# A gated cross-attention block: extra products of a slot placed ahead of the value products and read in the same slot

**Profile.** How to read it: one execution, slowest core, us unless ns; L and a number is a source line. 1 busy time by engine, 2 the same in 40 slices (tenths; PEclk the granted TensorE clock), 3 DMA queues, 4 the chain that set the end, 5 groups by cost and what they waited for, 6 DMA issues and landing times.

```text
span 250.9 us, 4099 instructions
## 1 busy us (share of the span) xinstructions
PE 164.7 (66%) x1403; PEld 73.3 (29%) x1403; DVE 148.3 (59%) x336; ACT 119.0 (47%) x168; POOL 101.4 (40%) x190
## 2 busy tenths in 40 slices
PE   2533558849678578775769878756975759773513
PEld 1300232314342322342325233422341315251311
DVE  5529817746786656858693547675677562526130
ACT  2330027978378845534566434453455555631301
POOL 4489625514155802613289023502250260445340
PEclk9999995797999977979995558995699997967575
DMA  5555696980006341000525210000000000000000
GB/s 164 106 167 110 178 258 182 252 168 0 5 13 76 93 123 44 3 3 1 65 45 150 66 44 21 3 3 3 21 5 1 5 25 3 21 0 21 0 22 21
DMA packets 18936, 15.61 MB, mean 62 GB/s; under 512 B 2226, under 2 KB 18628, under 8 KB 18916
## 3 DMA queue, kind: packets, MB, share of 16 engines
q1 hardware_dynamic: 17472, 14.63, 24.2%
q10 hardware_dynamic: 1444, 0.72, 1.0%
HBM read 5.65 MB, written 1.05 MB: 27 GB/s over the span
## 4 chain that ended last, share of the span: by engine, by line
PE 32%; DVE 29%; SPq 13%; issue 10%; DMA 5%; ACT 4%; POOL 4%; POOLq 1%; ACTq 0%; DVEq 0%
DVE nmx L769 15%; SPq L260 8%; PE ps_exp L973 5%; PE ps_max L965 5%; PE ps_max L1043 4%; PE ps_max L1061 4%; DMA rows<-negm 4%; PE ps_max L1005 4%; PE ps_pv L994 3%; DVE hs L831 3%; DVE hb L826 3%; PE ps_exp L1051 2%; DVE x_sb L838 1%; DMA probs<-in_mask_Bx1x_fk 1%; ACT probs L611 1%
## 5 line engine op out<-in xcount | busy, mean ns | idle before, releaser
L769 DVE TENSOR_REDUCE nmx<-ps_max 128x2 f32<-128x512 f32 x128 | 82.2, 685 | 63.7 <-PE ps_max L965 63.7
L611 ACT ACTIVATE probs<-ps_exp 128x1024 f32<-128x1024 f32 x64 | 64.8, 1015 | 43.7 <-PE ps_exp L973 43.5
L994 PE MATMUL ps_pv<-probs,v_aug 128*32 128x256 f32 x512 | 46.9, 443 | 7.0 <-ACT yT L645 3.2
L965 PE MATMUL ps_max<-rows 64*128 64x256 bf16 x256 | 30.2, 320 | 15.7 <-DVE nmx L769 7.3
L973 PE MATMUL ps_exp<-rows 64*128 64x256 bf16 x256 | 28.9, 310 | 6.7 <-DMA rows<-negm 5.7
L353 POOL TENSOR_SCALAR rstd<-mv 128x1 f32<-128x1 f32 (+1 forms) x13 | 3.2, 244 | 64.4 <-DVE mv L817 50.5
L965 PEld LDWEIGHTS ps_max<-rows 64*128 64x128 bf16 x256 | 12.5, 106 | 26.4 <-DVE nmx L769 9.6
L1043 PE MATMUL ps_max<-w1T,yT 128*128 128x512 bf16 x32 | 13.4, 518 | 10.0 <-DVE x_sb L812 5.2
L600 ACT ACTIVATE negm<-ps_pv 32x256 bf16<-32x256 bf16 x16 | 5.9, 369 | 29.1 <-PE ps_pv L1025 29.1
L826 DVE SCALAR_TENSOR_TENSOR hb<-hb,ps_max 128x512 f32<-128x512 f32 x16 | 10.9, 678 | 13.9 <-ACT hb L653 13.9
L994 PEld LDWEIGHTS ps_pv<-probs,v_aug 128*32 128x32 f32 x512 | 11.1, 115 | 24.4 <-issue 17.0
(11 more groups left out here) (125 smaller groups left out, 240.4 us busy)
## 6 DMA issues: line engine op xcount, KB each, us to landing
rows<-parts SPq DMA_DIRECT2D x36, 128.0 KB, 2.4
w_nat<-in_L_ffn_W SPq DMA_DIRECT2D x8, 256.0 KB, 4.9
rows<-parts SPq DMA_DIRECT2D x21, 64.0 KB, 2.1
out<-x_sb SPq DMA_DIRECT2D x8, 128.0 KB, 1.7
mask_b<-in_mask_Bx1x_fk SPq DMA_DIRECT2D x1, 768.0 KB, 4.8
rows<-aug_m SPq DMA_DIRECT2D x6, 128.0 KB, 5.0
rows<-aug_s SPq DMA_DIRECT2D x6, 128.0 KB, 4.8
x_sb<-in_x SPq DMA_DIRECT2D x1, 512.0 KB, 5.3
```

The source lines that it names most:

```text
L611: nc.scalar.activation(probs[:, s % PROBS, :], ps_exp[:, exp_at[("exp", s)] % 2, :], ACT.Exp).then_inc(S["exp_done"], 1)
L769: nc.vector.tensor_reduce(nmx[:, b % 2, :, u // UQ * U + hh * UQ + u % UQ], ps_max[:, at % VEC, :].rearrange("t (c s) -> t c s", c=DC), AX ...
L965: ins = nc.tensor.matmul(bank[:, c * T:(c + 1) * T], at_rows(0, b, h)[:, c * 128:(c + 1) * 128], at_rows(1, b, h), start=True, stop=True)
L994: ins = nc.tensor.matmul(ps_pv[32 * j:32 * j + 32, 0:T], v_aug[:, b // 2 % 2, v0:v0 + 32], probs[:, g % PROBS, o:o + T], start=(half == 0 ...
```

**Old kernel.**

- median of 3 executions: 251.2 us (250.31 to 253.68)
- the profiled execution: its own time, its span: 253.48 us, 250.9 us
- PE (matmul) busy: 164.7 us, 66%
- DVE busy: 148.3 us, 59%
- ACT busy: 119.0 us, 47%
- POOL busy: 101.4 us, 40%
- row maxima (L769), 128 of them: 82.2 us busy, 63.7 us of idle time before them
- mean granted TensorE clock, 75 to 110 us, 110 to 150 us: 0.88, 0.76
- chain that ended last: PE, DVE: 32%, 29%

**Task.**

```
q = Wq @ layernorm(x) + bq;  k = Wk @ ctx + bk;  v = Wv @ ctx + bv
dot  = einsum('bhdt,bhds->bhts', q, k) / sqrt(8)          # T = S = 256
dot  = mask * dot - (1 - mask) * 1e6
amap = softmax(dot, axis=-1) * mask
x = x + tanh(g_xattn) * einsum('bhts,bhds->bhdt', amap, v)

h = silu(bitlinear(layernorm(x), W1))      # 256 -> 1024
x = x + tanh(g_ffn) * bitlinear(h, W2)     # 1024 -> 256
# bitlinear(x, w): x rounded to 8 bits by the maximum of its row, w to {-1, 0, 1} by its mean
```

**Modification.** The tables move VectorE's and GpSimd's reading of the extra products one slot earlier: the same slot as the product. On TensorE the products that use `ps_max` (`w_total`, `v`, `att`, `back`, `up0`, `up1`, `down`) move ahead of the value products of their slot; those that use `ps_exp` or `ps_pv` (turned weights, `k`, `q`, `shift`, `y_turn`, `h_turn`) stay behind them. ScalarE's list is as it was. The maxima of h and of y and the quantisation on GpSimd also move one slot earlier.

```diff
-        DVE_ENTRY = {"nm0": 3 - AHEAD, "nm1": 7 - AHEAD, "att": 11, "back": 13, "y_max": 15, "silu0": 20, "silu1": 22,
-                     "h_max0": 23, "h_max1": 24, "down": 31}
-        POOL_ENTRY = {"y": 13, "y_quant": 15, "h_quant": 24}
+        DVE_ENTRY = {"nm0": 3 - AHEAD, "nm1": 7 - AHEAD, "att": 10, "back": 12, "y_max": 14, "silu0": 19, "silu1": 21,
+                     "h_max0": 22, "h_max1": 23, "down": 30}
+        POOL_ENTRY = {"y": 12, "y_quant": 14, "h_quant": 23}
...
-        V_PE, V_DVE = -7, -6
+        V_AT = -7
...
-        W_DVE = {"w_total": 6}
+        W_DVE = {"w_total": 5}
...
-        def of_v(at, first, s):
-            return [("v", p) for p in range(PAIRS) if s == (2 * U * p + at if p else first)]
+        def of_v(s):
+            return [("v", p) for p in range(PAIRS) if s == (2 * U * p + V_AT if p else -1)]
...
                     for c in range(DC):
                         max_scores(to_max[0], s + AHEAD, 0, c)
                         max_scores(to_max[1], s + AHEAD, 1, c)
+
+                for what, i in pe_events(s):
+                    if what == "w_total":
+                        weight_totals()
+                    if what == "v":
+                        project(what, i, take_vec(("v", i))).then_inc(S["vec_full"], 1)
+                    if what == "att":
+                        gather_heads(i)
+                    if what == "back":
+                        turn_back(i)
+                    if what in ("up0", "up1"):
+                        up(i, int(what[-1]))
+                    if what == "down":
+                        down(i)
                 if 2 <= s < SLOTS + 2:
                     attend(s // 2 - 1, s % 2)
                 for what, i in pe_events(s):
-                    if what == "w_total":
-                        weight_totals()
                     if what in ("w_turn1", "w_turn2"):
                         turn_weights(int(what[-1]) - 1)
                     if what in ("k", "q"):
                         project(what, i, take_exp((what, i))[:, 0:512]).then_inc(S["exp_full"], 1)
-                    if what == "v":
-                        project(what, i, take_vec(("v", i))).then_inc(S["vec_full"], 1)
                     if what in ("shift0", "shift1"):
                         turn_shift(i, int(what[-1]))
-                    if what == "att":
-                        gather_heads(i)
-                    if what == "back":
-                        turn_back(i)
                     if what == "y_turn":
                         turn_y(i)
-                    if what in ("up0", "up1"):
-                        up(i, int(what[-1]))
                     if what == "h_turn":
                         turn_h(i)
-                    if what == "down":
-                        down(i)
```

More of the change, by code:

```diff
@@ L175, in of_weights @@
             return [(w, 0) for w, at in table.items() if s == at]
-        def of_v(at, first, s):
-            return [("v", p) for p in range(PAIRS) if s == (2 * U * p + at if p else first)]
+        def of_v(s):
+            return [("v", p) for p in range(PAIRS) if s == (2 * U * p + V_AT if p else -1)]
         def pe_events(s):
-            return of_weights(s) + of_pair(PE_PAIR, s) + of_v(V_PE, -1, s) + of_entry(PE_ENTRY, s)
+            return of_weights(s) + of_pair(PE_PAIR, s) + of_v(s) + of_entry(PE_ENTRY, s)
         def dve_events(s):
-            return of_entry(DVE_ENTRY, s) + of_weights(s, W_DVE) + of_v(V_DVE, 0, s) + of_pair(DVE_PAIR, s)
+            return of_entry(DVE_ENTRY, s) + of_weights(s, W_DVE) + of_v(s) + of_pair(DVE_PAIR, s)
         def act_events(s):
@@ L189, in pool_events @@
         def pool_events(s):
-            return of_weights(s) + of_entry(POOL_ENTRY, s) + of_v(V_DVE, 0, s) + of_pair(POOL_PAIR, s)
+            return of_weights(s) + of_entry(POOL_ENTRY, s) + of_v(s) + of_pair(POOL_PAIR, s)
         MIX = ("h_turn",)
```

**Outcome.** Faster: a run takes 8.0% less time than it did.

| | before | changed |
|---|---|---|
| median | 252.25 us (250.31 to 253.68, 4 runs) | 232.19 us (231.52 to 237.53, 4 runs) |
| ratio | | 0.9201, 95% interval 0.9107 to 0.9295 |
| span of the profiled execution | 250.9 us | 235.4 us |
| mean granted TensorE clock in it | 0.838 | 0.852 |
| PE, DVE busy | 164.7, 148.3 us | 157.4, 148.6 us |

The change made the kernel 20 us faster, where 6 us were forecast. Single executions of a kernel can fall into a slower state, which the ratios leave out, and the profiled execution of the changed kernel was such a one, of 237.53 us (the other three: 231.5 to 232.6 us at clocks of 0.864 to 0.891), so its rows explain 15.5 of the 20 us.

What follows compares the result with a forecast made beforehand. VectorE and TensorE taking turns over a bank was held to bound the kernel: about 7 us an entry, less 4.7 of new waits and TensorE's own work, left 1 us for six entries: 251.2 - 6 = 245.5 us, rounded; range 238.5 to 255.

Steps and rivals of the forecast that it cites:

- two engines take turns over a bank: Before the row maxima: VectorE idles 40.4 us between 75 and 215 us, about 7 us for each of eight entries.
- the bank was to be free when TensorE comes to it: At the extra product: its bank is free, and VectorE reads it during value products and next scores; no separate size.
- the new wait: Silu waiting for ScalarE's tanh: 3.1 us idle in up0's slot, an estimated 1.6 in up1's, 4.7 us together.
- TensorE's own row of work: Gathering, scores and values on TensorE eat more of the 7 us, leaving 1 us for each of six steady entries.
- The strongest way to the other side: Silu0 and silu1 delay following maxima and the next bank, about 1 us an entry net: 257.5 us; slower by over 2%: 0.17.

**Why the prediction was right in its mechanism and wrong in its size.**

**Main cause.** The 20 us come from VectorE reading an extra product in the slot in which TensorE makes it. With only the tables changed that set VectorE's and GpSimd's slots, and TensorE's order as before, the kernel took 231.99 us against 253.36, ratio 0.907, as much as the whole change (0.920) gives; with TensorE's order changed alone it took 283.75 us, 30 us more. The old tables left the bank of an extra product unread behind the next slot's two maxima, so that TensorE's next product, scores, and VectorE's next maxima came one after another. With the whole change, VectorE's idle time before the maxima went from 63.7 to 28.0 us.

**Right: what bound the kernel, and what the change removes.** The prediction said that two engines take turns over a bank, and that VectorE stands idle for it, about 7 us an entry. In five entries of the steady stretch (from 78.76 to 200.52 us before, from 80.18 to 185.25 after) the waits before the maxima fell from 39.1 to 3.0 us, 7.2 an entry. One part did not hold: the bank was to be free when TensorE comes to it. TensorE still waits for silu before it turns the heads back, 8.2 us in five times, 6.1 before. What went is VectorE's wait behind that, since the scores for the next maxima are made earlier.

**Right in place, too large: the new wait.** The prediction had silu wait for ScalarE, whose tanh stands behind the copy of the turned h: 3.1 us in the slot of the first half of the feed-forward product and 1.6 in that of the second, 4.7 an entry. The wait is there, but it measured 14.2 us in the five entries, 2.8 an entry (the smallest pair 0.51 and 0.50, the largest 2.10 and 1.45 us), where the kernel before had none. The sum took value products and the turn of h from a stretch at half clock, 1.08 and 0.97 us; in the changed kernel's slot at 151 us they are 0.64 and 0.62. That takes 0.8 off the 3.1, an estimated 2.3, and 2.10 was measured. A wait that the prediction did not name, for the gathered heads, came to 3.8 us in the five entries, 0.8 each.

**Wrong: the step from the terms to the price.** 7 less 4.7 leaves 2.3 us an entry. The forecast then cut this to 1 us for "TensorE's own row of work", which no row showed to be a limit, and counted six entries: 6 us (251.2 less 6 is 245.2, not 245.5). Measured, 7.2 less 2.8 less 0.8 is 3.6 us an entry, and the five entries took 121.8 us before and 105.1 after, 3.3 us less each. So two terms failed: the new wait was put 1.9 us too high, and the discount of 1.3 us had no row behind it. The five entries gained 16.7 us and the first two lost 2.0; the rest of the way from the profiles' 15.5 us to the medians' 20 lies in executions that were not traced. In the trace with the tables alone, an execution of 230.23 us, the five entries took 102.5 us, 3.8 us less each than before.

**Why TensorE's own work did not eat the gain.** In the old schedule the turn back and the scores lay in series with VectorE's readings, so every us of them counted, and counted more at the lower clock. In the kernel before, the step from the end of silu to the start of the next maxima took 1.07 us where its rows are at full clock (115.45 to 116.52 us) and 1.74 us at half clock:

```profile
140.62 0.68 DVE L826 SCALAR_TENSOR_TENSOR hb<-hb,ps_max 128x512 f32<-128x512 f32 x1
...
141.35 0.69 PE L1013 MATMUL ps_max<-ident,attT 128*128 128x128 f32 x2 [0.97 <-DVE hb L826]
...
141.97 0.61 PE L973 MATMUL ps_exp<-rows 64*128 64x256 bf16 x4
...
142.37 0.64 PE L965 MATMUL ps_max<-rows 64*128 64x256 bf16 x4
...
143.04 1.29 DVE L769 TENSOR_REDUCE nmx<-ps_max 128x2 f32<-128x512 f32 x2 [1.03 <-PE ps_max L965]
```

In the new schedule the step is 0: the maxima follow silu at once. TensorE was busy for 79.2 of the 105.1 us of the five entries, so its row of work left room. With the second value product of each head cut from 256 to 32 columns, which leaves out part of the value sums, both kernels were granted less clock; the old schedule took 15 us more (253.4 to 268.1, clock about 0.73), the new one 2 (232.2 to 234.3, clock about 0.80).

**The clock's part.** In the entries that gained nearly 5 us, the kernel before also had the lower clock, so part of the 20 us may be clock. At like mean clocks most of it stays. The kernel before took 251.4 and 254.1 us at 0.865 and 0.868, the changed one 232.6 at 0.864: 18.8 and 21.5 us apart. With three products made twice, one execution of the kernel before took 264.7 us at 0.899, and the changed one 248.4 to 248.9 at 0.896 to 0.903: 16 us apart. A line through the kernel before's 20 executions beside the experiments (0.806 to 0.877) falls by about 0.7 us for each 0.01 of clock, and by 0.3 without the four longest; carried on to 0.884, the changed kernel's clock, it gives 251 to 252 us, so that 2 us or so would be clock. This is an estimate. But a mean over the kernel hides where the clock is low. In single entries at like, high clocks the whole change gained about 1 us, the tables alone 2.2, and with the products made twice it was 0.2 and 2.8, against 4.8 or 4.9 where the kernel before was at a lower clock. How these 4.8 us divide between order and clock is open, and so is why the new schedule is granted more (0.94 against 0.83 over the five entries).

**The strongest way to the other side** was that silu holds up the maxima behind it, 257.5 us. It does hold them up, but the scores for them are made meanwhile; it costs 2.8 us an entry in the steady stretch, against the 7.2 removed.

**What to carry to other kernels.**

When a producer and a consumer share a few banks in rotation, look at the slot in which the consumer reads, before looking at the producer's order: reading a product one slot late, behind other readings, put the two engines in series here. Moving the producer earlier without moving the reader made it worse, since its wait then stood ahead of work that had filled it. When a removed idle time and a new one have both been worked out from rows, take them over the same stretch and at the granted clock of that stretch, and take their difference; a further discount needs a row of its own.

**What the runs showed of the hardware.**

Less work for TensorE in the same schedule went with a lower granted clock and a slower kernel: with the second value product of a head cut from 256 to 32 columns the clock went from 0.83 to 0.88 down to 0.70 to 0.76, TensorE's busy time went up from 164.7 to 175.0 us, and the median from 253.4 to 268.1 us. In the changed kernel the same cut took the clock from 0.86 to 0.89 down to 0.80 to 0.81. More work went with a higher one: with three products made twice the kernel before was granted 0.86, 0.86, 0.90 and 1.0 in four executions, against 0.81 to 0.87. The one at 0.90 took 11 us more for an estimated 23 us of added work (2.9 us an entry by its rows at full clock), but the one at 1.0 took 319.1 us, and no trace shows why. The low stretches of the kernel before are at one half (1.2 of 2.4 GHz), as from 136 to 152 us.

The Trainium skill, TensorE: Matmul & The Clock Gate, Part 1, says that the default state is the throttled one and that activity releases it; the four runs agree in direction.
